# A preloaded ternary layer, a reordered projection and a Newton-Schulz iteration in rounds of two and three

## The diff under test

Three things change. First, the ternary layer: its weights are loaded within the window attention (`load_after`); the sum over them stands behind home 0, threshold and ternary weights at home 1. The bias no longer goes to x by GpSimd: a matmul with one row of ones puts it into each of four PSUM banks (`bias_pe`), and the product of the chunk is added on top. Products come chunk by chunk between the transposes.

Second, the start of the test-time training: TensorE makes q, k, v of the first four tiles as soon as two chunks are transposed, and other tiles between the other transposes; ScalarE's order is written out new; only the first chunk of keys is scaled and transposed ahead of the loop, the other three chunks are scaled in iterations 0, 2 and 4 of the first loop and their tiles transposed in pairs in iterations 2, 3, 5, 6, 8 and 9 (before: two chunks ahead, scaling in 1 and 3, pairs in 4, 5, 8 and 9).

Third, Newton-Schulz: two rounds. The first is as it was. The second does not make Q·X but makes a third A and polynomial from products (`third_pe`), multiplies all three polynomials and then makes the update. The queries are transposed at three other places, and the reciprocal of their norms (L3207, L3209) moves from between the loops to iteration 0 of the second loop.

```diff
@@ Attention.sp @@
+        self.load_after(e)
         half = None
@@ WindowAttention @@
+    def home_pe(self, e, w, c):
+        super().home_pe(e, w, c)
+        if c == 1:
+            self.after.sum_pe(e, w, self.k.b(2 * self.in_slot("turn", c)))
+    def home_dve(self, e, w, c):
+        if c == 1:
+            self.after.level_dve(e, w, self.k.b(2 * self.in_slot("turn", c)))
+        super().home_dve(e, w, c)
+        if c == 0:
+            self.after.reduce_dve(e, w)
+        if c == 1:
+            self.after.three_dve(e, w)
@@ Ternary @@
+    def bias_pe(self, e, c):
+        row = self.bias[0:1, :].unsqueeze(1).to_broadcast([1, 4, 128])
+        e.matmul(self.bank(c), self.k.c("ones")[0:1, :], row, start=True, stop=False, skip_group_check=True)
...
+    def reduce_dve(self, e, w):
...
+        e.tensor_reduce(self.sa, self.wt, AX.X, ADD, apply_absolute_value=True).then_inc(S.sa.sem, 1)
+    def level_dve(self, e, w, bank):
+        w.wait_ge(self.S.sum, 1)
+        w.mark(e.tensor_scalar(self.dl, bank[:, 0:1], 1.0 / 16384, 0.7, MUL, MUL))
+        w.own()
@@ Ternary.act @@
-        self.ln.act(e, w, self.before.S.stats, (2, 3))
-        self.f.act(e, w)
+        self.ln.act(e, w, ready, (2,))
+        self.f.chunk_act(e, w, 0)
+        self.ln.act(e, w, ready, (3,))
+        for c in range(1, 4):
+            self.f.chunk_act(e, w, c)
@@ Ternary.pool @@
-        e.tensor_tensor(k.X, k.X, self.bias.unsqueeze(1).to_broadcast([128, NT, 128]), ADD).then_inc(S.xb.sem, 1)
@@ Ttt @@
-    PAIRS = (4, 5, 8, 9)
+    PAIRS = (2, 3, 5, 6, 8, 9)
...
+    def third_pe(self, e, w, step):
...
+        for m in range(3):
+            w.wait_ge(S.P, self.poly(step, 3, m))
+            e.matmul(self.odd(m, 0), self.nsP1[m], self.nsA[m], start=True, stop=True).then_inc(S.u1.sem, 1)
+        for m in range(3):
             e.matmul(self.even(m, 128), self.nsP[m], self.nsP1[m], start=True, stop=True).then_inc(S.q1.sem, 1)
+        for m in range(3):
+            w.wait_ge(S.u1a, self.power(step, 2, m))
+            e.matmul(self.odd(m, 128), self.nsP1[m], self.nsB[m], start=True, stop=True).then_inc(S.u2.sem, 1)
+        for m in range(3):
+            w.wait_ge(S.q1a, self.power(step, 1, m))
+            w.wait_ge(S.u2a, self.power(step, 2, m))
+            e.matmul(self.even(m, 256), self.nsA[m], self.nsA[m], start=True, stop=True).then_inc(S.aa.sem, 1)
+        for m in range(3):
+            w.wait_ge(S.P, self.poly(step, 4, m))
+            e.matmul(self.odd(m, 256), self.nsP[m], self.nsQ[m], start=True, stop=True).then_inc(S.q1.sem, 1)
@@ Ttt.pe @@
+        self.f.chunk_pe(e, w, self.ln.wait_rows, 0)
+        self.f.chunk_pe(e, w, self.ln.wait_rows, 1)
...
+        self.qkv_pe(e, w, range(0, 4))
+        self.f.chunk_pe(e, w, self.ln.wait_rows, 2)
+        w.all(self.before.ends)
+        self.qkv_pe(e, w, (6, 7))
+        self.f.chunk_pe(e, w, self.ln.wait_rows, 3)
+        self.f.wait(w, 3)
+        self.qkv_pe(e, w, (4, 5))
@@ Ttt.dve @@
         self.keys_dve(e, w, 0)
+        self.keys_dve(e, w, 1)
         self.reduce_dve(e, w, 0, 0)
-        self.keys_dve(e, w, 1)
         self.scale_dve(e, w, 0)
+        self.keys_dve(e, w, 2)
         self.reduce_dve(e, w, 0, 1)
-        self.keys_dve(e, w, 2)
-        self.scale_dve(e, w, 1)
+        self.keys_dve(e, w, 3)
         self.reduce_dve(e, w, 0, 2)
-        self.keys_dve(e, w, 3)
         self.reduce_dve(e, w, 0, 3)
...
-                if step == 0 and i in (1, 3):
-                    self.scale_dve(e, w, 2 + i // 2)
+                if step == 0 and i in (0, 2, 4):
+                    self.scale_dve(e, w, 1 + i // 2)
@@ Ttt.act @@
+        self.value_act(e, w, 0)
+        self.query_act(e, 0)
+        self.square_act(e, w, 0, 0)
+        self.value_act(e, w, 1)
+        self.root_act(e, w, 0)
+        self.query_act(e, 1)
+        self.square_act(e, w, 0, 1)
+        self.square_act(e, w, 0, 2)
...
+        self.value_act(e, w, 3)
+        self.query_act(e, 3)
+        w.wait_ge(S.ktp, 1)
+        e.copy(self.kT[:, 0:512], k.b(0)).then_inc(S.kT.sem, 1)
         self.root_act(e, w, 3)
```

353 lines of the change are left out of this document (195 added, 158 removed).

## The computation

```python
def ternary_quantize(w):                       # the ternary layer
    delta = 0.7 * jnp.mean(jnp.abs(w))
    return jnp.where(w > delta, 1.0, jnp.where(w < -delta, -1.0, 0.0))
out = jnp.einsum('bsd,od->bso', input, ternary_quantize(weight) * alpha) + bias

def _newton_schulz(G, iters=5):                # test-time training
    X = G / (norm(G) + 1e-7)                   # transposed where G is tall
    for _ in range(iters):
        A = X @ X.T
        X = 3.4445 * X + (-4.775 * A + 2.0315 * (A @ A)) @ X
    return X
q, k, v = split(x @ qkv_w + qkv_b)             # q, k: norm per head of 8, scale, bias
theta = {gate, val, proj}                      # 128x512, 128x512, 512x128
def loss(p): return mean((swish(k @ p.gate) * (k @ p.val) @ p.proj - v) ** 2)
for _ in range(2):
    theta -= 0.1 * newton_schulz(grad(loss)(theta))
o = swish(q @ theta.gate) * (q @ theta.val) @ theta.proj @ proj_w + proj_b
```

## Baseline

| | before |
|---|---|
| median of 3 runs | 1702.01 us (1695.06 to 1702.26) |
| profiled execution: time, span | 1705.52 us, 1703.6 us |
| mean granted TensorE clock | 0.878 |
| busy: TensorE, VectorE, ScalarE, GpSimd | 75%, 58%, 39%, 39% |
| chain that ended last | PE 52%, DVE 13%, POOL 11%, issue 10%, DMA 5%, ACT 5%, SPq 3% |

### One profiled run, no edit

The page is one execution under the profiler, slowest core; times in us unless marked ns, Lnnn a source line. Parts: engine busy times, 40 slices in busy tenths (PEclk is TensorE's granted clock), DMA queues, the critical chain, the costliest instruction groups (busy, mean ns, idle before and its releaser), DMA issues.

```text
span 1703.6 us, 24020 instructions
## 1 busy us (share of the span) xinstructions
PE 1284.1 (75%) x8830; PEld 775.1 (45%) x8830; DVE 995.9 (58%) x1752; ACT 669.6 (39%) x1246; POOL 661.1 (39%) x648
## 2 busy tenths in 40 slices
PE   5467777531884678878786699769988998993998
PEld 2123332220552334344455344435565547683997
DVE  7899899860122988788444544456545554551333
ACT  3644233120442357677612345433323223241332
POOL 1378878277575510000133300135503530044443
PEclk9689899755897769899988799889999999986999
DMA  6247668011333322210011411150000000001112
GB/s 218 102 163 266 212 230 288 1 55 50 92 90 122 128 84 65 63 47 28 16 30 44 149 47 43 38 217 1 1 1 1 0 1 1 1 23 47 46 39 91
DMA packets 75445, 133.80 MB, mean 79 GB/s; under 512 B 12723, under 2 KB 39670, under 8 KB 74688
## 3 DMA queue, kind: packets, MB, share of 16 engines
q1 hardware_dynamic: 66400, 115.97, 20.8%
q0 software_dynamic: 8064, 13.87, 2.5%
q10 hardware_dynamic: 864, 2.43, 0.4%
HBM read 96.22 MB, written 38.38 MB: 79 GB/s over the span
## 4 chain that ended last, share of the span: by engine, by line
PE 52%; DVE 13%; POOL 11%; issue 10%; DMA 5%; ACT 5%; SPq 3%; POOLq 0%; DVEq 0%; ACTq 0%
PE ps L3533 5%; PE ps L1748 5%; POOL sb_arena L1018 5%; POOL xe L1116 3%; PE ps L3545 3%; PE ps L2115 2%; ACT sb_arena L2062 2%; PE ps L644 2%; DVE sb_arena L1814 2%; PE ps L2910 2%; PE ps L2907 2%; PE ps L2891 2%; PE ps L2098 2%; PE ps L2899 2%; PE ps L2901 2%
## 5 line engine op out<-in xcount | busy, mean ns | idle before, releaser
L1814 DVE TENSOR_REDUCE sb_arena<-ps 128x2 f32<-128x1024 f32 (+2 forms) x192 | 211.5, 1131 | 60.4 <-PE ps L2325 34.0
L2062 ACT ACTIVATE sb_arena<-ps 128x512 f32<-128x512 f32 (+1 forms) x320 | 160.3, 554 | 58.3 <-PE ps L2115 54.8
L644 PE MATMUL ps<-sb_arena,sb_const 128*128 128x512 f32 x256 | 137.7, 685 | 27.9 <-DVE sb_arena L837 27.9
L831 DVE TENSOR_TENSOR_SCAN sb_arena<-ps,sb_arena 128x1024 f32<-128x1024 f32 x64 | 145.0, 2280 | 3.5 <-issue 1.8
L1846 POOL CAST sb_arena<-sb_arena 128x8 bf16<-128x8 f32 (+2 forms) x32 | 6.5, 203 | 293.1 <-DVE sb_arena L1814 149.6
L1748 PE MATMUL ps<-sb_arena 128*32 128x256 f32 (+3 forms) x1856 | 117.6, 361 | 0.4 <-ACT sb_arena L2296 0.2
L3679 DVE TENSOR_TENSOR sb_arena<-sb_arena,ps 128x512 f32<-128x512 f32 x56 | 38.4, 687 | 112.4 <-PE ps L3533 112.4
L644 PEld LDWEIGHTS ps<-sb_arena,sb_const 128*128 128x128 f32 x256 | 56.6, 222 | 94.3 <-issue 54.8
L1116 POOL DMA_INDIRECT xe<-sb_arena x80 | 78.9, 986 | 51.2 <-issue 30.5
L1478 POOL DMA_INDIRECT y<-sb_arena x80 | 77.7, 972 | 39.6 <-ACT sb_arena L1432 21.4
L3384 POOL TENSOR_TENSOR sb_arena<-sb_arena 128x512 f32<-128x512 f32 x32 | 40.6, 1270 | 132.4 <-DVE sb_arena L3096 132.4
(11 more groups left out here) (470 smaller groups left out, 2903.1 us busy)
## 6 DMA issues: line engine op xcount, KB each, us to landing
sb_arena<-bcrows SPq DMA_DIRECT2D x80, 512.0 KB, 6.2
xe<-sb_one SPq DMA_DIRECT2D x31, 260.0 KB, 8.9
sb_Wreg<-e0w SPq DMA_DIRECT2D x24, 256.0 KB, 6.9
sb_arena<-xe SPq DMA_DIRECT2D x16, 325.0 KB, 3.3
y<-sb_zero SPq DMA_DIRECT2D x20, 256.0 KB, 6.8
sb_arena<-y SPq DMA_DIRECT2D x4, 1024.0 KB, 9.2
sb_Wreg<-e1w SPq DMA_DIRECT2D x16, 256.0 KB, 2.9
sb_Wreg<-e3gu SPq DMA_DIRECT2D x1, 4096.0 KB, 13.1
```

Source lines behind the costliest of these rows:

```text
L644: t = e.matmul(k.b(self.Y + c), k.c("ident"), self.hc[i % 4][:, c * 512:(c + 1) * 512], start=False, stop=n == 15)
L831: e.tensor_tensor_scan(self.hh[i % 3], k.pair(2 * (i % 2)).rearrange("p c t -> p (c t)"), self.dB[i % 3], 0.0, MUL, ADD).then_inc(S.scan.s ...
L1814: e.tensor_reduce(dst, src, AX.X, MAX).then_inc(S.mxr.sem, 1)
L2062: e.activation(self.PT[s % 4][:, 2 * h:2 * h + 2, 0:n], bank[:, :, 0:n], ACT.Exp, scale=self.scale).then_inc(S.ex.sem, 1)
```

## Forecast, written ahead of the run

TensorE bounds the loop, VectorE the ternary adds, dependent chains the projections and Newton-Schulz. Terms -8.0 - 5.6 + 2.0 - 5.6 + 1.5 - 5.7 + 0.5 + 0.5 = -20.4 us, from median 1702.01 to 1682; range 1674 to 1692.

## On the chip

New time over old: 0.987, so faster.

The changed kernel takes 1678.06 us (median of four runs, 1672.05 to 1682.34) against 1702.13 us for the kernel before, timed beside it: ratio 0.987, 95% interval 0.984 to 0.990. That is 24 us or 1.3% less; the forecast was 1682, 20 us less. The profiled execution took 1679.48 us, its span is 1677.4 us against 1703.6.

What follows compares the result with a forecast made beforehand.

Steps and rivals of the forecast that it cites:

- Ternary layer: Between window attention and projections: threshold, comparison and GpSimd bias add leave, first add moves from 1105.45 to about 1097.45; -8.0 us.
- Projections: From ternary layer to first loop: earlier tiles, one scaling and one key copy fewer ahead; -5.6 us, range -3 to -7.5.
- rival (a): Projections do not gain, ScalarE's and GpSimd's chain sets the loop's start, and exposed scaling adds 1.5 us; 1689, chance 0.18.
- First loop: Key scaling exposed on VectorE in iteration 0 (+1.6) and two more pairs of transposed tiles (0.4); +2.0 us.
- Newton-Schulz, first step: Between the loops: no third X or third Gram product, update reached at 1282.1; -5.6 us.
- Second loop: VectorE's 2.0 us on query norms move into its iteration 0, an exposed place; +1.5 us.
- Second step: Newton-Schulz after the second loop: shorter chain to the update, query transposes moved, last copy exposed; -5.7 us.
- Insertions: Inside window attention: weights' sum and threshold +0.5 us (0 to 2.5), weight load on SyncE's queue +0.5 (0 to 1.5).
- (b): Bias matmuls keep TensorE at the higher clock, so projections and the loop's first matmuls run faster; 1679, chance 0.10.
- (c): Clock falls in Newton-Schulz's long third round, 128-column groups double, +4 us a step; 1690, chance 0.05.
- (d): Newton-Schulz's extra round gives nothing, its products as long as what they replace, 11.3 us stay; 1693, chance 0.04.
- (e): Slower than before: TensorE stays at the lower clock into the first loop; four slow iterations give 1708, chance 0.03.

Runs made afterwards that it cites:

- bias_late: Changed kernel with chunk 0's product straight after its transposes, bias matmuls of chunks 2 and 3 behind products of chunks 1 and 2; median 1681.70 us, ratio 0.990.
- ns_three: Changed kernel with the earlier three-round Newton-Schulz products (third X, its transposes and Gram product), all else as changed; median 1681.97 us, ratio to before 0.991.
- recip_ahead: Changed kernel with the query norms' reciprocal moved from iteration 0 of the second loop to just ahead of it; median 1676.16 us, ratio to before 0.987.
- best2: Changed kernel with 128-row bias, chunk 1 scaling and reciprocal ahead of loops, unread matmuls in five gaps, third chunk's scaling in iteration 0; 1669.90 us, ratio 0.982.

## Afterwards

### Why the prediction was right, step by step

- **Ternary layer** (-8.0; measured -5.67, -5.0 to -6.9 over six traces). The mechanism is as told, and the size was off for the reason that the step itself priced: "At the lower level the bias matmuls take twice as long and the adds start 2 us later." I had taken the higher level. With 128-row bias matmuls T is 5.07, which is -8.05.
- **Projections** (-5.6; measured -6.70, 24.3 to 26.4 us in the traces with the new start and without fillings or bias_late's order, so -5.9 to -7.9). Right, inside its -3 to -7.5 in all but one; rival (a), no gain, falls. The spread is mostly the clock at the first four q, k, v tiles, 2.75 to 4.44 us. From the first ternary add the eight tiles end after 17.04 us (forecast 17.15; 19.48 before), so 2.4 us were won up to there, 0.84 of them because the first four tiles held the chain for 3.58 us and not 4.42, and 4.3 behind it. The rest, to the loop, was forecast at 9.45 us and took 8.50: ScalarE's nine operations took 3.86 us from 1119.25, not 4.7, since the forecast took 0.48 for each, and the two roots held the chain for 0.14 each. The reading "eight tiles back to back" of before skips the four transposes between the two groups of four tiles (1121.89 to 1122.33), which changes nothing in the sum.
- **First loop** (+2.0; measured +0.71). 0.77 us of it is luck: the first pair of matmuls ran at the higher level, as in one other of the eleven traces without fillings. At equal clock it is +1.48: 1.27 for the scaling (forecast 1.6) and 0.2 for the two pairs (0.4). The third L2944, forecast at 13.8 us, was at 12.72, and at 13.48 in the traces with a slow start.
- **Newton-Schulz, first step** (-5.6). From the first square product to the update 25.06 became 19.14, -5.9: 4.66 the round (ns_three), 1.26 the reciprocal moved away. So the total came out and its parts did not: the forecast took all of its 5.6 for the round, since its 9.10 us before held the reciprocal too. From the second round's last polynomial to the update it is 4.03 us (forecast 4.4). The stage as a whole gained 4.98, since its start ran at the lower clock for longer (8.53 us against 7.59).
- **Second loop** (+1.5; +1.35 by recip_ahead).
- **Second step** (-5.7; -5.86 without the clock's -1.12 at its start). From square product to update -6.56, the last queries' copy +0.70.
- **Insertions** (+0.5 and +0.5; +0.62 in the traces compared). The comparison took 0.28 us in its new place against 3.24 beside GpSimd, as the forecast had it; the rule weighed there (the Trainium skill, SBUF — State Buffer, section SBUF: two separate sides) agrees, and best2 shows the same lengthening again. Sum and threshold cost 0.25 us by the distance of the two homes (forecast 0.5). The load costs its queue 1 us; its effect on the end is not resolved.

The sum, -20.4, met -21.65 in the changed stretches: the errors (+2.3 ternary, -1.1 projections, -1.3 loop, -0.7 Newton-Schulz, -0.2 second loop, -0.4 insertions) cancel for the most part, so that the sum came this close is in part luck. The other 4.55 us are scatter: L1671, ahead of every edit, is reached between 960.0 and 970.2 us in 14 traces, and the rest takes 255.5 to 259.9. Of the rivals, (b) held for the loop's first pair only, and not because of the bias matmuls, in which the clock fell; (c), (d) and (e) did not happen.

### What to carry to other kernels

Work moved into an engine's idle time is free only if what this engine waits for does not slow the work down: the scaling cost nothing in front of the first sigmoid, where VectorE waits for ScalarE, and 50% more than its own time where VectorE waits for GpSimd. Before a transpose is moved, follow the queue of the engine that copies its result, since everything behind that copy waits for it too. Price a stage that starts after idling at both clock levels and take the lower unless a row shows the higher; where TensorE idles 1 to 2 us ahead of dependent products, 128-row matmuls that nobody reads are worth a try.

### What the runs showed that I had not expected

- The granted clock fell at one-row matmuls (0.54 in the second pair in after) and not during the same matmuls with 128 rows (1.00), although the records show TensorE busy throughout in both. In all eight traces with one-row matmuls it fell within them or at most 0.8 us behind the first pair; in the three with 128 rows it fell over 7 us behind the second pair, in best2 not before the loop.
- With the gaps of 1.9 and 1.5 us filled, the start of a Newton-Schulz stage took 6.18 us six times of six; without, 19 times of 22 it took 1.1 to 2.6 us more. The point at which the clock falls is not tied to the program: unchanged code started the same stage at 6.2 or at 8.8 us. The Trainium skill (TensorE: Matmul & The Clock Gate, section Part 1: The HAM clock gate) says likewise that the point of the transition varies from run to run.
- ScalarE's table load of 1.28 us ahead of the first sigmoid, and not the loop's first matmul, set the loop's first forward pass in the trace of after: TensorE's pair was done before it.
